# Many-head attention: negative maxima as two rows of the turned queries instead of picking matmuls

**Profile.** How to read it: one execution, slowest core, us unless ns; L and a number is a source line. 1 busy time by engine, 2 the same in 40 slices (tenths; PEclk the granted TensorE clock), 3 DMA queues, 4 the chain that set the end, 5 groups by cost and what they waited for, 6 DMA issues and landing times. The chain is left out here.

```text
span 3717.2 us, 100336 instructions
## 1 busy us (share of the span) xinstructions
PE 3196.6 (86%) x35658; PEld 2030.7 (55%) x35677; DVE 2561.0 (69%) x7117; ACT 1956.6 (53%) x4030; POOL 1446.4 (39%) x1540
## 2 busy tenths in 40 slices
PE   6688888888588578989896999999797999999878
PEld 5545555555365345555553666666554566666644
DVE  6767777777434478888885777767455777777667
ACT  4446666665344256666664555555333555555422
POOL 1233333333455433333332445444222544545334
PEclk9879999999699789999997999999998999999989
DMA  2220000000022200000001111111011111111011
GB/s 82 68 79 7 6 6 6 6 6 1 10 79 83 71 8 8 6 7 6 7 2 23 25 29 25 27 28 23 19 44 29 30 23 29 23 29 28 15 44 46
DMA packets 171478, 101.23 MB, mean 27 GB/s; under 512 B 81306, under 2 KB 154572, under 8 KB 171340
## 3 DMA queue, kind: packets, MB, share of 16 engines
q1 hardware_dynamic: 167244, 91.02, 9.5%
q0 software_dynamic: 4096, 8.40, 0.8%
HBM read 34.23 MB, written 20.45 MB: 15 GB/s over the span
## 5 line engine op out<-in xcount | busy, mean ns | idle before, releaser
L2288 POOL TENSOR_TENSOR win_swapped<-win_raw,win_w_sin 128x512 f32<-128x512 f32 x256 | 320.7, 1275 | 681.3 <-DVE win_turned L2279 681.3
L2009 PE MATMUL win_bank<-win_w_w_qkv,win_h_t 128*128 128x512 f32 x768 | 394.2, 637 | 4.0 <-ACT win_raw L2208 2.0
L917 DVE TENSOR_REDUCE mha_neg_top<-mha_ps_s 128x2 f32<-128x512 f32 x512 | 340.7, 686 | 81.3 <-PE mha_ps_s L520 80.1
L733 ACT ACTIVATE gqa_probs<-gqa_ps_st 128x384 f32<-128x384 f32 x512 | 249.5, 495 | 221.4 <-PE gqa_ps_st L535 218.6
L733 ACT ACTIVATE mha_probs<-mha_ps_st 128x512 f32<-128x512 f32 x512 | 290.9, 602 | 128.2 <-PE mha_ps_st L526 127.9
L2297 POOL TENSOR_TENSOR win_turned<-win_turned,win_swapped 128x1024 f32<-128x1024 f32 x128 | 301.6, 2356 | 18.2
L2338 DVE TENSOR_REDUCE win_neg_top<-win_ps_s 128x4 f32<-128x512 f32 x256 | 165.2, 688 | 139.2 <-PE win_ps_s L2032 139.2
L2208 ACT COPY win_raw<-win_bank 128x512 f32<-128x512 f32 x256 | 149.5, 586 | 193.4 <-PE win_bank L2009 178.6
L914 DVE TENSOR_REDUCE gqa_neg_top<-gqa_ps_s 128x1 f32<-128x128 f32 x512 | 146.2, 285 | 137.9 <-PE gqa_ps_s L531 136.6
L915 DVE TENSOR_REDUCE gqa_neg_top<-gqa_ps_s 128x1 f32<-128x256 f32 x512 | 211.5, 413 | 0.0
L2009 PEld LDWEIGHTS win_bank<-win_w_w_qkv,win_h_t 128*128 128x128 f32 x768 | 123.0, 192 | 145.1 <-ACT win_raw L2208 82.1
(11 more groups left out here) (351 smaller groups left out, 9354.8 us busy)
## 6 DMA issues: line engine op xcount, KB each, us to landing
win_v_ext<-win_v_ext SPq DMA_DIRECT2D x64, 260.0 KB, 3.4
win_v_ext<-win_v_ext SPq DMA_DIRECT2D x64, 130.0 KB, 3.3
moe_rows_in<-in_const_zeros SPq DMA_DIRECT2D x20, 256.0 KB
moe_xs<-moe_rows_in SPq DMA_DIRECT2D x20, 256.0 KB
moe_rows_out<-moe_y SPq DMA_DIRECT2D x20, 256.0 KB, 2.3
sha_x_in<-in_x SPq DMA_DIRECT2D x32, 128.0 KB, 2.2
net_x_res<-in_x SPq DMA_DIRECT2D x32, 128.0 KB, 2.3
gqa_x_in<-net_x_res SPq DMA_DIRECT2D x32, 128.0 KB, 2.0
```

Source lines behind the costliest of these rows:

```text
L733: act.activation(probs[:, (u ^ 1) % 8, 0:n_cols], ps_st[u % 2][:, 0:n_cols], ACT.Exp, scale=scale)\
L917: last = dve.tensor_reduce(neg_top[:, :, h:h + 1], ps_s[h % 2][:, :].rearrange("p (t c) -> p t c", t=TILES), AX_X, ALU.max, negate=True)
L2009: pe.matmul(bank[t][:, :], h_t[:, t * P:(t + 1) * P], w_qkv[:, c, :], start=True, stop=True).then_inc(sem[done], 1)
L2288: pool.tensor_tensor(b[:, :, :, a:a + LD // 2], x[:, :, :, other:other + LD // 2], sin[c][:, :, a:a + LD // 2].unsqueeze(2).broadcast_to(h ...
```

**Old kernel.**

| what | value |
|---|---|
| time, median of 3 runs | 3718.71 us (3716.61 to 3720.02) |
| the profiled execution's own time | 3719.01 us |
| its span | 3717.2 us |
| mean granted clock of TensorE | 0.953 |
| TensorE matmuls, busy | 3196.6 us (86%) |
| VectorE, busy | 2561.0 us (69%) |
| ScalarE, busy | 1956.6 us (53%) |
| GpSimd, busy | 1446.4 us (39%) |
| maxima copied in the gated stage, first and last start | 220.0 and 939.1 us |
| the same in the ungated stage | 1334.4 and 1967.7 us |

**Reference program.**

```python
scores = jnp.einsum('bthd,bshd->bhts', q, k) / np.sqrt(HD)   # HD = 8, 16 heads
...
scores = jnp.where(causal[None, None], scores, -jnp.inf)     # gated stage only
attn = jax.nn.softmax(scores, axis=-1)
out = jnp.einsum('bhts,bshd->bthd', attn, v)
```

**Modification.** The key rows get a constant 1.0 in places 48 and 49 of each head, which were zero. When the maxima of a sequence are turned and copied, SyncE moves them by four transfers from m_t into rows 48 and 49 of each half of the turned queries: eight rows of 512 bytes into one row each. The key scores then contain the maximum, and the picking matmuls are gone; the two key score matmuls stand beside the two of the query scores. The first key scores of a sequence wait for the four transfers. The maxima are turned, and copied by ScalarE, ahead of x. LAG stays 2.

```diff
--- before.py
+++ after.py
@@ -348,6 +348,7 @@
 ROWS = 64
 QUADS = HEADS // 4
 LAG = 2
+TOP_ROWS = slice(48, 50)
 
 
 def many_head_attention(nc, n_seq, x_res, out_res, consts, w, gated, ahead=()):
@@ -412,6 +413,7 @@
                  "at_copied z_done z_tanh_ready gated_ready y_done y_taken var_ready rstd_ready bias_added zeroed")
         sem = {k: room.sem(k) for k in names.split()}
         x_loaded = [room.sem(f"x_loaded{r}") for r in range(3)]
+        m_moved = [room.sem(f"m_moved{r}") for r in range(3)]
         next_weights = Ahead(room, ahead)
         block = room.block()
 
@@ -442,6 +444,16 @@
         def _(sp):
             def load(s):
                 sp.dma_start(x_in[s.slot][:, :, :], seq(x_res, s.n)).then_inc(x_loaded[s.slot], 16)
+
+            def move_tops(s):
+
+
+                sp.wait_ge(sem["mt_copied"], s.n + 1)
+                for c in range(2):
+                    for low in range(2):
+                        at, row = ROWS * c + low * HEADS // 2, ROWS * c + TOP_ROWS.start + low
+                        sp.dma_start(q_t[s.slot][row:row + 1, :, :], m_t[s.slot][at:at + HEADS // 2, :])\
+                          .then_inc(m_moved[s.slot], 16)
 
             for n in range(3):
                 load(Step(0, n))
@@ -454,11 +466,15 @@
                     if gated:
                         sp.wait_ge(sem["x_ms_ready"], (s - 2).n)
                     load(s)
+                    move_tops(s - 3)
             for n in range(n_seq - 2, n_seq):
                 sp.wait_ge(sem["xt_done"], n - 2)
                 if gated:
                     sp.wait_ge(sem["x_ms_ready"], n - 2)
                 load(Step(0, n))
+                move_tops(Step(0, n - 3))
+            for n in range(n_seq - 3, n_seq):
+                move_tops(Step(0, n))
             next_weights.wait(sp)
 
         @block.tensor
@@ -507,7 +523,6 @@
                     ht = u ^ 1
                     half = slice(ROWS * (ht % 2), ROWS * (ht % 2) + ROWS)
                     qa, ka, out_t = q_t[a.slot][half, ht // 2, :], k_t[a.slot][half, kgroup(ht), :], ps_st[u % 2]
-                    pick, m = consts["pick"][half, ht // 2, :], m_t[a.slot][half, :]
                     late, from_q = (out_t[:, S:3 * P], slice(P, S)) if gated else (out_t[:, S:2 * S], slice(0, S))
                 if s is not None:
                     if gated:
@@ -515,15 +530,13 @@
                     else:
                         pe.matmul(out[:, 0:S], q[:, 0:P], k[:, :], start=True, stop=True)
                 if a is not None:
-                    pe.matmul(out_t[:, 0:S], pick, m, start=True, stop=False)
+                    pe.matmul(out_t[:, 0:S], ka[:, 0:P], qa, start=True, stop=not gated)
                 if s is not None:
                     last_s = pe.matmul(wide, q[:, P:S], k[:, :], start=not gated, stop=not gated)
                     if not gated:
                         last_s.then_inc(sem["s_done"], 1)
                 if a is not None:
-                    pe.matmul(late, pick, m[:, from_q], start=False, stop=False)
-                    pe.matmul(out_t[:, 0:S], ka[:, 0:P], qa, start=False, stop=False)
-                    last_t = pe.matmul(late, ka[:, P:S], qa[:, from_q], start=False, stop=not gated)
+                    last_t = pe.matmul(late, ka[:, P:S], qa[:, from_q], start=not gated, stop=not gated)
                     if not gated:
                         last_t.then_inc(sem["st_done"], 1)
                 if gated and s is not None:
@@ -611,17 +624,17 @@
                             pe.wait_ge(sem["max_done"], s.n * HEADS + (h - 1))
                     if turned:
                         if u == 0:
-                            pe.wait_ge(sem["mt_copied"], a.n + 1)
+                            pe.wait_ge(m_moved[a.slot], a.turn * 64 + 64)
                         if not (isinstance(a.n, int) and a.n == 0 and u < 2):
                             pe.wait_ge(sem["exp_done"], a.n * HEADS + (u - 1))
                     both_scores(s if do_scores else None, h, a if turned else None, u)
                     if h == 0:
-                        if do_front:
-                            begin(s + 1, 0, attend, finish)
                         if attend:
                             if not do_scores:
                                 pe.wait_ge(sem["y_taken"], (s - 2).n)
                             turn_m(s - 1)
+                        if do_front:
+                            begin(s + 1, 0, attend, finish)
                     if finish and h == 2:
                         weigh_values(s - 2, 3)
                     if attend and h in (7, 11, 15):
@@ -718,10 +731,10 @@
                    .then_inc(sem["z_tanh_ready"], 1)
 
             def step(s, do_scores, attend, finish, do_front):
+                if attend:
+                    take_m(s - 1)
                 if do_front:
                     begin(s + 1, 0)
-                if attend:
-                    take_m(s - 1)
                 for h in range(HEADS):
                     a, u = (s - 2, h + HEADS - LAG) if h < LAG else (s - 1, h - LAG)
                     if finish if h < LAG else attend:
@@ -994,6 +1007,8 @@
 
             dve.memset(q_rows[:, :, :].bitcast(U32), 0)
             dve.memset(k_rows[:, :, :].bitcast(U32), 0)
+            dve.drain()
+            dve.memset(k_rows[:, :, TOP_ROWS], 1.0)
             dve.memset(m_rows[:, :, :].bitcast(U32), 0)
             for r in range(3):
                 dve.memset(v_ext[r][:, :, :, :], 0.0)
```

**Forecast.** TensorE was taken as busiest (89.8 us of 100 ungated, 88.4 gated), VectorE behind it. Ungated 0, gated +0.5 and 0.1 for later x made about +0.6 us per pair, times 32 +19 us: 3738 us, range 3680 to 3795.

**Outcome.** The kernel now needs 4.1% more time.

The changed kernel takes 3872.51 us (3863.78 to 3879.18, 4 runs) against 3719.05 us before (4 runs): a ratio of 1.0409, 95% interval 1.0397 to 1.0422. The direction was forecast, but the size (+153 us instead of +19) lies outside the range.

What follows compares the result with a forecast made beforehand.

Steps and rivals of the forecast that it cites:

- 0.6 us per pair: Both many-head stages: ungated 0, gated +0.5 us, 0.1 for the later x; times 32, +19 us. Chance slower 0.58.
- picks removed: Key score matmuls of each head: without the picking matmuls, 1.7 us per sequence come back ungated, 1.6 us gated.
- maxima turned ahead of x: Start of each step: turning x behind the maxima hides nothing, costs TensorE some idle time; 0.1 us over a pair.
- the third head's wait: Four transfers issued by SyncE before the third head's key scores: start 1.7 us later ungated, some 2.1 us gated.
- the wait would show more in the gated stage: Third head, gated stage: the projection between is shorter (fewer columns), so some 2.1 us of wait against 1.7 ungated.
- Its reason for not counting all: Ungated sequence: the maxima keep VectorE at 16.9 us of 20.4, so about half of TensorE's 3.5 us counts.
- The way to a faster kernel that the forecast weighed: Both stages: transfers overlap, wait grows only 1.0 us, 1.8 us of TensorE's time returns per sequence; 3668 us, chance faster 0.28.

**Why the prediction was right in its direction and wrong in its size.**

The main cause of the loss is the new wait. The third head of every sequence now waits until SyncE has issued four transfers in turn, 2.65 us, and the last has landed. With the same kernel, as many transfers (into a tile that nobody reads, so the maxima are left out of the exponents) and no wait for them at the third head the time was 3715.2 us instead of 3872.5: the wait costs 157 us, about 2.5 us in each of 64 sequences, with the fall of the clock behind it. With the wait (and the new order of the turns) put on the old score form, picks and all, the time rose from 3719 to 3922.6. With two transfers instead of four, the same bytes, it fell to 3762.4. The forecast named this wait and placed it where it is; that step holds, and the direction follows from it.

The forecast added its terms up to 0.6 us per pair of one gated and one ungated sequence; 4.56 us were measured. Of the 3.96 us between them, 2.1 are time that the missing picks did not give back, 1.1 the new order of the turns, and 0.7 the longer wait. So the wait is the cause of the loss, but the size was missed mainly by the picks.

The costs in us per sequence, each the difference of two kernels (picks removed, with the transfers issued but not waited for at the third head, against the kernel before; then maxima turned ahead of x; then the wait added). The steps influence each other, so another order of taking them would share them out differently:

| term | forecast, gated | measured, gated | forecast, ungated | measured, ungated |
|---|---|---|---|---|
| picks removed | -1.6 | -0.50 (23.20 to 22.70) | -1.7 | -0.68 (20.43 to 19.75) |
| maxima turned ahead of x | 0.1 for the pair | +0.99 (22.70 to 23.69) | in the 0.1 | +0.22 (19.75 to 19.97) |
| the third head's wait | +2.1 | +2.23 (23.69 to 25.92) | +1.7 | +2.30 (19.97 to 22.27) |

- The wait was sized by bounds from other transfers. One issue of a large load took 0.49 us, but one of these took 0.63 us, and four took 2.65 us; from the last issue's start to the third head it was about 1.9 us (3.88 us from the first issue, less the 2.0 us until the last one began) where 1.7 was assumed. The ungated wait came out 0.6 us longer than forecast, the gated one 0.1 us. That the wait would show more in the gated stage, with its shorter projection, did not hold (2.23 against 2.30 us). The gated figure is near in part by luck: it also holds a fall of the clock from 0.95 to 0.92, which was not in the forecast.
- The Trainium skill ("DMA: Bandwidth & Descriptors", section "Issuing engines are not separate DMA queues") says that the sequencer's time to start a transfer is usually small relative to the transfer. Here it was not: one issue was 0.63 us beside some 1.9 us from the last issue's start to the use, and four in turn were 2.65 us of the 3.88 us from the first issue to the use. The measurement decides.
- The step that failed most is what the missing picks give back: of TensorE's estimated 3.5 us ungated and 2.6 us gated the forecast counted 1.7 and 1.6 us, shares that no row gave, and 0.68 and 0.50 us came back. The heads themselves did shrink as forecast: their score matmuls start in two pairs 0.12 us apart, where the last of six started 0.34 us after the first. Its reason for not counting all was that the maxima keep VectorE busy for 16.9 us of an ungated 20.4; but that is all of VectorE's work, and the maxima are 10.6 us of it (340.7 us in 32 sequences). In the ungated stage TensorE's busy time fell by 2.4 us per sequence (359.29 us of 400 at 20.43 us a sequence before, 322.46 at 19.75 with the picks alone removed), but 1.75 us of that came back as idle time. The wait of TensorE's weight loads for maxima grew from 35.2 to 51.2 us of 400, and their wait for ScalarE's copies of the queries from 18.7 to 27.0. So the next engines in the chain set more of the pace than was allowed for, VectorE first. This part is read from the waits, not tested apart.
- In the gated stage the clock took some of it. Without picks and with the maxima turned first TensorE has thin stretches (0.92 us of 2 busy), and behind some of them the granted clock fell to half. The mean was 1.00 before, 0.97 with the picks alone removed, and 0.95 with the maxima turned first as well. In that last kernel, eight matmuls per sequence that nobody reads, put into these stretches, brought the clock to 1.00, a gated sequence from 23.69 to 22.88 us, and the kernel from 3715.2 to 3688.3 us.
- The other failed step is the term of 0.1 us a pair for turning the maxima ahead of x; it measured 1.21. The forecast named the idle time and sized it too small. With neither wait nor picks, the old order took 3675.3 us and the new one 3715.2: 40 us. In the trace of the changed kernel TensorE stands idle for 0.55 us until VectorE has split the maxima, and x, which filled that time before, now comes after it and pushes the projection back. In the gated stage the clock fell as well, 0.97 against 0.95; its share was not tested apart.
- The forecast left the clock out altogether. In the changed kernel it was 0.92 gated and 0.96 ungated; with TensorE kept busy during the wait it was 0.97 and 1.00, and the time fell by 34 us to 3838.3. Against the wait's 157 us that is about a fifth, as far as this one run tells (the gated clock was not fully restored); the idle time itself is the larger part.
- The Trainium skill ("TensorE: Matmul & The Clock Gate", section "HAM oscillation — how this bites in real kernels") describes a wait for a transfer in every round of a loop that lets the clock fall back each time. The trace agrees in part: in the gated stage the clock went to 0.50 behind a gap in which TensorE was busy for 0.45 of 2 us, but in the ungated stage it stayed at 1.00 behind one gap (0.08 of 2 us busy) and went to 0.50 behind the next (0.00 of 2). It also fell behind thin stretches that were no transfer's wait.
- The way to a faster kernel that the forecast weighed, a wait of only 1.0 us and 1.8 us of TensorE's time back per sequence, failed on both halves: the wait was 2.2 to 2.3 us, and 0.5 to 0.7 us came back.

**What to carry to other kernels.**

Work taken off one engine is worth only what the next wait leaves of it: here an estimated 2.6 to 3.5 us of TensorE's time per sequence returned 0.5 to 0.7 us, while one transfer chain put between a producer and a consumer two heads later cost 2.2 to 2.3. Before a value is sent by transfers on the path, count the issues in turn on the issuing engine as well as the landing, and make them few: halving the number took 110 us off at the same bytes.

**What had not been expected of the hardware.**

- An issue's time did not grow with the bytes: 0.63 us (median) for 4 KB from eight rows, 0.61 us for 8 KB from sixteen rows, 0.56 us for a load of 128 KB in the changed kernel (0.49 us in the kernel before).
- The clock can be lost by removing work: with the picks alone removed the gated stage went from 1.00 to 0.97, with the maxima turned first as well to 0.95. In the latter kernel eight matmuls per sequence that nobody reads gave 27 us back.
- With two transfers in place of four, and their wait kept, the gated clock was 0.99, above the 0.95 of the kernel that does not wait for its transfers, though TensorE was busy for 404.9 of 500 us in the first and 420.4 in the second. So a busier TensorE did not mean a higher clock here.
